# One router product pair for the two tanh chunks, and a later split of Wv

### What does this kernel compute?

```python
xn = layernorm(x)                                   # 8 x 1024 x 512
q, k, v = xn @ Wq.T, xn @ Wk.T, xn @ Wv.T
s = softmax(q @ k.T / sqrt(512)) @ v
flat = xn.reshape(-1, 512)
scores = relu(flat @ W1 + b1) @ W2 + b2             # hidden 256, experts 16
gate = sigmoid(tanh(flat @ Wg1 + bg1) @ Wg2 + bg2)  # hidden 256, one output
top = argmax(softmax(scores * gate))
g = silu(flat * expert_scales[top] + expert_biases[top])
out = x + s * g
```

### Which lines change?

The weights of the two tanh chunks are no longer put into w2s (which shrinks from four slices to three). VectorE multiplies the first tanh chunk with its column of Wg2 and adds the second one, weighted with its own, so that one chunk is left; its high and low part go through one product pair against a slice that has 1.0 in the gate's column. That pair is issued two units after the last h unit instead of one, and the logits of a half are turned one unit later. A bank of an h unit counts as read once ScalarE has evacuated it. GpSimd starts its split of Wv after the third h_lo subtraction instead of only after the normalisation.

```diff
--- before.py
+++ after.py
@@ -60,6 +60,8 @@
     for u, (kind, _, _) in enumerate(units):
         ranks = {"h": h_rank, "s": s_rank}.get(kind, yv_rank)
         ranks[u] = len(ranks) + 1
+    GATE = HC // 2
+    split_rank = {u: units[u][1] * (GATE + 1) + min(units[u][2], GATE) + 1 for u in h_rank if units[u][2] != GATE}
     last_h = [HC - 1, HC + KC + HC - 1]
     first_s = [u for u, (kind, n, c) in enumerate(units) if kind == "s" and c == 0]
     first_v = first_s[0] + NT
@@ -99,7 +101,7 @@
             hs = [sb(f"h_{p}", [P, 2, BANK], F32R, dies) for p in ("hi", "lo")]
         rows = sb("rows", [P, GS, 2 * D], F32)
         with ExitStack() as dies:
-            w2s = sb("w2s", [P, HC, P], F32R, dies)
+            w2s = sb("w2s", [P, HC // 2 + 1, P], F32R, dies)
         most = sb("most", [P, BANK], F32)
         most_wide = sb("most_wide", [P, TH, P], F32)
         w2raw = sb("w2raw", [P, HC, LO], F32)
@@ -189,6 +191,7 @@
 
         unit_full = sem("unit_full")
         act_done = sem("act_done")
+        gate_sum = sem("gate_sum")
         h_hi = sem("h_hi")
         h_lo = sem("h_lo")
         yv_hi = sem("yv_hi")
@@ -314,6 +317,7 @@
             invert_std(2)
             invert_std(3)
 
+            pool.wait_ge(h_lo, GATE + 1)
             pool.wait_ge(normed, NT)
             pool.wait_ge(wv_loaded, 16)
             pool.tensor_copy(wvT[0][:], wv_raw[:]).then_inc(wv_hi, 1)
@@ -371,12 +375,19 @@
                 act.wait_ge(unit_full, u + 1)
                 if kind == "h":
                     r = h_rank[u]
-                    if r > 2:
-                        act.wait_ge(h_lo, r - 2)
+                    freed = n * (GATE + 1) + max(c - 1, 0)
+                    if freed:
+                        act.wait_ge(h_lo, freed)
                     act.activation(h[:, (r - 1) % 2, :], src, ACT.Relu if c < HC // 2 else ACT.Tanh,
                                    bias=bcol[:, c:c + 1]).then_inc(act_done, 1)
+                    if c == GATE:
+                        return
+                    if c == HC - 1:
+                        act.wait_ge(gate_sum, 2 * n + 2)
+                        split_hi(hs[0][:, (split_rank[u] - 1) % 2, :], h[:, 0, :], h_hi)
+                        return
                     act.wait_ge(act_done, r)
-                    split_hi(hs[0][:, (r - 1) % 2, :], h[:, (r - 1) % 2, :], h_hi)
+                    split_hi(hs[0][:, (split_rank[u] - 1) % 2, :], h[:, (r - 1) % 2, :], h_hi)
                 elif kind == "y":
                     split_hi(yT[0][:, c, n * BANK:(n + 1) * BANK], src, yv_hi)
                 elif kind == "s":
@@ -487,8 +498,19 @@
                 src = ps[:, UNIT_BANKS[u % 4], :]
                 if kind == "h":
                     r = h_rank[u]
-                    dve.wait_ge(h_hi, r)
-                    split_lo(hs[1][:, (r - 1) % 2, :], h[:, (r - 1) % 2, :], hs[0][:, (r - 1) % 2, :], h_lo)
+                    if c == GATE:
+                        dve.wait_ge(act_done, r)
+                        dve.tensor_scalar(h[:, 0, :], h[:, 0, :], w2raw[:, c, E:E + 1], None,
+                                          ALU.mult).then_inc(gate_sum, 1)
+                        return
+                    if c == HC - 1:
+                        dve.wait_ge(act_done, r)
+                        dve.wait_ge(gate_sum, 2 * n + 1)
+                        dve.scalar_tensor_tensor(out=h[:, 0, :], in0=h[:, 1, :], scalar=w2raw[:, c, E:E + 1],
+                                                 in1=h[:, 0, :], op0=ALU.mult, op1=ALU.add).then_inc(gate_sum, 1)
+                    slot, src_slot = (split_rank[u] - 1) % 2, 0 if c == HC - 1 else (r - 1) % 2
+                    dve.wait_ge(h_hi, split_rank[u])
+                    split_lo(hs[1][:, slot, :], h[:, src_slot, :], hs[0][:, slot, :], h_lo)
                     return
                 if kind == "s":
                     softmax_max(n, c)
@@ -642,9 +664,10 @@
                 split_lo(A[1][:, v, :], ps[:, v, :], A[0][:, v, :], a_lo)
             dve.wait_ge(w2_loaded, (1 + HC // 2) * 16)
             dve.wait_ge(w2_split, 1)
-            dve.tensor_copy(w2s[:, :, 0:LO], w2raw[:]).then_inc(w2_split, 1)
+            dve.tensor_copy(w2s[:, 0:GATE, 0:LO], w2raw[:, 0:GATE, :]).then_inc(w2_split, 1)
             dve.wait_ge(w2_split, 2)
-            split_lo(w2s[:, :, LO:2 * LO], w2raw[:], w2s[:, :, 0:LO], w2_split)
+            split_lo(w2s[:, 0:GATE, LO:2 * LO], w2raw[:, 0:GATE, :], w2s[:, 0:GATE, 0:LO], w2_split)
+            dve.memset(w2s[:, GATE, E:E + 1].bitcast(F32), 1.0).then_inc(w2_split, 1)
 
             dve.wait_ge(x_loaded[2], 16)
             moments(2)
@@ -669,7 +692,7 @@
                     xt_lo_part(6)
                     xt_lo_part(7)
                 for half in range(NH):
-                    if u == last_h[half] + 1:
+                    if u == last_h[half] + 2:
                         turn_logits(half)
                 if u == last_h[1] + 3:
                     route_scores()
@@ -770,7 +793,7 @@
 
             def unit_read(u):
                 if u in h_rank:
-                    pe.wait_ge(h_lo, h_rank[u])
+                    pe.wait_ge(act_done, h_rank[u])
                 elif u in s_rank:
                     pe.wait_ge(st_copied, s_rank[u])
                 else:
@@ -781,10 +804,11 @@
                 r = h_rank[u]
                 half, c = units[u][1], units[u][2]
                 if r == 1:
-                    pe.wait_ge(w2_split, 3)
-                pe.wait_ge(h_lo, r)
+                    pe.wait_ge(w2_split, 4)
+                pe.wait_ge(h_lo, split_rank[u])
                 for part in range(2):
-                    mm = pe.matmul(ps[:, ROUTER_BANKS[half], :], w2s[:, c, :], hs[part][:, (r - 1) % 2, :],
+                    mm = pe.matmul(ps[:, ROUTER_BANKS[half], :], w2s[:, min(c, GATE), :],
+                                   hs[part][:, (split_rank[u] - 1) % 2, :],
                                    start=(c == 0 and part == 0), stop=(c == HC - 1 and part == 1))
                 if c == HC - 1:
                     mm.then_inc(r_full, 1)
@@ -858,8 +882,10 @@
                 else:
                     mm = products(dst, lambda a, k: xnT[a][:, k, n * P:(n + 1) * P], lambda m, k: wvT[m][:, k, :])
                 mm.then_inc(unit_full, 1)
-                if u and units[u - 1][0] == "h":
+                if u and u - 1 in split_rank and units[u - 1][2] < GATE:
                     w2_products(u - 1)
+                if u - 2 in last_h:
+                    w2_products(u - 2)
                 if u == 4:
                     turn_x(4)
                     turn_x(5)
```

### What did one profiled run look like?

One profiled execution on the slowest core, in us unless ns is written; L12 is line 12 of the kernel. 1 busy time (PEld: TensorE's weight loads), 2 busy tenths in 40 slices (PEclk: granted clock), 3 DMA queues, 4 the chain that ended last, 5 costly groups with the idle time before them and its releaser, 6 DMA issues.

```text
span 189.7 us, 2170 instructions; the slowest of 8 cores (188.1 to 189.7 us)
## 1 busy us (share of the span) xinstructions
PE 179.9 (95%) x828; PEld 148.3 (78%) x828; DVE 122.4 (65%) x218; ACT 68.9 (36%) x116; POOL 52.2 (28%) x43
## 2 busy tenths in 40 slices
PE   6599799969999999999999999999999999999993
PEld 5477588758888888888887888888888888888892
DVE  1578998579312176427778788999543999951341
ACT  3425854333234312213351767743320495000000
POOL 1454924930000000083330265420000099400000
PEclk9879999999999999999999999999999999999999
DMA  4999710000000000049992000392000101021111
GB/s 81 324 305 309 262 53 3 0 0 0 3 0 2 0 0 0 3 118 184 239 246 97 3 0 0 60 301 81 5 0 0 55 0 55 5 111 55 55 55 55
DMA packets 7434, 14.84 MB, mean 78 GB/s; under 512 B 1408, under 2 KB 1920, under 8 KB 7296
## 3 DMA queue, kind: packets, MB, share of 16 engines
q1 hardware_dynamic: 6272, 10.52, 17.6%
q0 software_dynamic: 1152, 4.19, 8.9%
HBM read 12.61 MB, written 2.10 MB: 78 GB/s over the span
## 4 chain that ended last, share of the span: by engine, by line
PE 85%; DVE 7%; DMA 4%; POOL 1%; SPq 1%; ACT 1%; issue 0%
PE ps L717 56%; PE ps L827 23%; DMA xn<-x 4%; DVE xn L476 3%; PE ps L787 2%; DVE h_lo L455 2%; DVE st L465 1%; PE ps L729 1%; POOL rstd L302 1%; PE ps L742 1%; PE ps L802 1%; PE ps L809 0%; PE ps L795 0%; ACT h L376 0%; ACT h_hi L355 0%
## 5 line engine op out<-in xcount | busy, mean ns | idle before, releaser
L827 PE MATMUL ps<-V_hi,PT_hi 128*128 128x512 f32 (+1 forms) x72 | 26.6, 370 | 0.0
L827 PE MATMUL ps<-V_hi,PT_lo 128*128 128x512 f32 (+1 forms) x72 | 26.4, 366 | 0.0
L827 PE MATMUL ps<-V_lo,PT_hi 128*128 128x512 f32 (+1 forms) x72 | 26.3, 366 | 0.0
L717 PE MATMUL ps<-yT_hi,xnT_hi 128*128 128x512 f32 x64 | 25.0, 390 | 0.0
L717 PE MATMUL ps<-yT_hi,xnT_lo 128*128 128x512 f32 x64 | 24.9, 389 | 0.0
L717 PE MATMUL ps<-yT_lo,xnT_hi 128*128 128x512 f32 x64 | 24.9, 389 | 0.0
L327 POOL DMA_INDIRECT rows<-expert_table,expert x8 | 8.6, 1081 | 50.0 <-DVE expert L550 41.1
L340 POOL TENSOR_TENSOR total<-total,st_keys 128x512 f32<-128x512 f32 x12 | 18.7, 1556 | 8.8 <-ACT st_keys L403 7.6
L388 ACT ACTIVATE st_keys<-ps 128x512 f32<-128x512 f32 x16 | 9.6, 598 | 26.4 <-PE ps L717 26.4
L455 DVE TENSOR_TENSOR PT_lo<-st_keys,PT_hi 128x512 fp32r<-128x512 f32 x16 | 18.7, 1184 | 0.0
L455 DVE TENSOR_TENSOR h_lo<-h,h_hi 128x512 fp32r<-128x512 f32 x8 | 8.8, 1103 | 12.6 <-ACT h_hi L355 12.6
(11 more groups left out here) (105 smaller groups left out, 358.0 us busy)
## 6 DMA issues: line engine op xcount, KB each, us to landing
xres<-x SPq DMA_DIRECT2D x1, 2048.0 KB, 10.6
out<-xres SPq DMA_DIRECT2D x7, 256.0 KB, 2.0
wk_raw<-Wk SPq DMA_DIRECT2D x4, 256.0 KB, 6.3
xn<-x SPq DMA_DIRECT2D x2, 512.0 KB, 8.0
w1g_raw<-W1g SPq DMA_DIRECT2D x4, 256.0 KB, 10.1
xn<-x SPq DMA_DIRECT2D x1, 1024.0 KB, 12.0
wv_raw<-WvT SPq DMA_DIRECT2D x1, 1024.0 KB, 11.2
wq_raw<-Wq SPq DMA_DIRECT2D x3, 256.0 KB, 7.1
```

The source lines that it names most:

```text
L717: mm = pe.matmul(dst, stat(a, k), mov(m, k), start=(k == 0 and s == 0), stop=(k == KC - 1 and s == 2))
L827: mm = pe.matmul(dst, PT[n][a][:, c, first:first + P], V[m][:, c, cols], start=(c == 0 and s == 0), stop=(c == NT - 1 and s == 2))
```

### What were the times without the change?

| what | before |
|---|---|
| time, median of 3 runs | 192.27 us (191.57 to 193.01) |
| the profiled execution's own time | 191.46 us |
| its span, slowest core (core 1; cores 188.1 to 189.7) | 189.7 us |
| TensorE (PE) busy | 179.9 us, 95% of the span, 828 matmuls |
| VectorE (DVE) busy | 122.4 us, 65% |
| ScalarE (ACT) busy | 68.9 us, 36% |
| GpSimd (POOL) busy | 52.2 us, 28% |
| chain that ended last | PE 85%, DVE 7%, DMA 4% |
| granted clock of the slowest core | 0.99 |

### What was predicted before the run?

TensorE was taken to bound the kernel from 26 to 80 us; 0.9 + 1.65 = 2.55 us off 192.27 gave 189.7, plus 0.2 us for later logits: 189.9 us, between 189.0 and 191.3.

### What happened to the run time?

The kernel now needs 1.4% less time.

The changed kernel took 189.44 us against 192.25 us for the kernel before in the same runs: ratio 0.9855, 95% interval 0.9826 to 0.9885, so 2.8 us or 1.45% faster. One disturbed run of each kernel, about 10% longer, stands outside the ratio. The profiled execution took 189.51 us, and its slowest core's span went from 189.7 to 187.7 us.

The account below looks back on a forecast made before the run.

Parts of the forecast that it names:

- TensorE bounds the stretch, and what is taken off it comes off the end: From 26 to 80 us TensorE is busy almost without a break, at granted clock 1.0, products 0.22 to 0.23 us apart.
- Four router products fewer are 0.9 us: One router pair less in each half takes four products of 0.23 us, 0.9 us, off TensorE's path.
- The wait is worth 1.65 us and goes whole: Ahead of the first half's last router pair, TensorE's 1.65 us wait for h_lo should vanish entirely.
- The pair later and Wv later together remove the wait: Last pair one unit (2.7 us) later, Wv's split only after its h_lo: the 1.65 us wait should go.
- VectorE's added work, 0.7 us per half, costs nothing: One scaling and one weighted sum less one subtraction, about 0.7 us per half, on an engine idle half the stretch.
- 0.2 us were added for the second half's logits coming a unit later: Second half's logits, a unit later, may push the routing on VectorE: 0.2 us added to the forecast.
- The feared turn: Wv's subtraction stretches two xnT_lo from 0.65 to 3.3 us each; time 194.3 us; slower by over 1% had chance 0.04.

### Why was the prediction right?

The main cause of the measured 2.8 us is a TensorE wait that is gone. In the kernel before, TensorE had to multiply the low part of the first half's last hidden chunk with the router weights, and VectorE's subtraction that makes this part took 3.26 us in place of 0.68, because GpSimd was splitting Wv. The product started 1.88 us after the one ahead of it instead of 0.23. With Wv's split put behind that subtraction, and nothing else changed, the time from the first product of the hidden layer (an h product) to the end, here called the units' time, fell by 1.90 us, of 2.70 us for the whole change; with that router pair moved one unit later alone it fell by 1.86 us. The rest, 0.88 us, comes from four products fewer.

Point by point:

- TensorE bounds the stretch, and what is taken off it comes off the end: right. It stayed at 36.00 us busy in 36 (44 to 80 us) and 50.00 in 50 (80 to 130 us), at a granted clock of 1.0, and nothing was given back there.
- Four router products fewer are 0.9 us: right. Between a kernel with the later Wv split and the later pair but all 16 router products, and the changed one with 12, lie 0.88 us.
- The wait is worth 1.65 us and goes whole: it went whole, but was undersized. It was worth 1.9 us. The 1.65 us were read as one gap between two product starts. The first product after the idle also takes a step of 0.34 us (40.16 to 40.50) in place of 0.23, which is 0.11 more. From the start of the unit ahead of the pair (a y unit, A times xn) to the start of the next one, the kernel before and the one with Wv's split later alone differ by 1.82 us (5.79 and 3.97, mean of the cores). Another 0.07 us had gone by the start of that y unit; on four of the 8 cores of the kernel before, the step inside the third router pair was 0.28 to 0.29 us instead of 0.23, and the rest of the 0.07 us is open. The line of the kernel before that ends the longer step:

```profile
40.50 0.40 PE L787 MATMUL ps<-h_lo,w2s 128*128 128x512 f32 x1
```

- The pair later and Wv later together remove the wait: right, though the prediction gave them as one cause. Either is enough (1.86 and 1.90 us), and both without the fold give no more (1.82 us). The later Wv split earns its place only with the fold (the two tanh chunks added up into one on VectorE), whose weighted sum reads two SBUF tensors: with the split early again, the changed kernel's units took 0.67 us more.
- VectorE's added work, 0.7 us per half, costs nothing: right. The scaling took 0.49 us and the sum 0.75, less one subtraction of 0.69: 0.55 us. With this work and four products fewer the units' time fell by 0.88 us, where the four steps alone make 0.90.
- 0.2 us were added for the second half's logits coming a unit later: this step failed. They cost nothing. In the kernel before, the routing already waited for the low part of the y unit two behind the pair, and the logits' transposes moved into time that VectorE had been idle. The experts were picked at 78.40 us with the units starting at 24.05, against 80.37 with 23.32 before: 54.4 against 57.1 us from the first h product, earlier by the same 2.7 us as the whole change. The lines of VectorE, kernel before and then changed:

```profile
72.39 0.69 DVE L455 TENSOR_TENSOR yT_lo<-ps,yT_hi 128x512 fp32r<-128x512 f32 x1 [1.89 <-ACT yT_hi L355]
80.20 0.17 DVE L550 TENSOR_SCALAR expert<-sm 128x8 uint32<-128x8 f32 x1
```

```profile
70.56 0.69 DVE L466 TENSOR_TENSOR yT_lo<-ps,yT_hi 128x512 fp32r<-128x512 f32 x1
78.23 0.17 DVE L572 TENSOR_SCALAR expert<-sm 128x8 uint32<-128x8 f32 x1
```

- The feared turn, the low part of the transposed x (xnT_lo) stretched by the later Wv split: it did not come. Beside GpSimd's subtraction two xnT_lo took 1.29 us, and 1.28 without. The earlier xnT_lo beside GpSimd's w1g_lo (four in 2.47 us) had told this right.

The two terms sized by what they measured, 0.88 and 1.82 us, sum to the 2.70 us of the units' time. Predicted were 2.35 in all. The wait was sized 0.17 us too small and 0.2 us were added for nothing; both errors went the same way, and the median of 189.44 us lies 0.5 us under the 189.9.

How GpSimd makes VectorE late shows in the ends. In the kernel before, GpSimd's subtraction ended at 39.56 and VectorE's subtraction for the low part of h (h_lo) at 40.11; with the pair moved alone 40.25 and 40.80; in the changed kernel with Wv early again 39.49, and the weighted sum ended at 40.04. Each time VectorE ends 0.55 us after GpSimd, whatever the time it started (36.85, 37.54, 36.41); over the 8 cores of each of the three kernels it is 0.54 to 0.57 us. The third h_lo of the kernel before was held in the same way by GpSimd's cast of Wv, which ended at 34.56; it ended at 35.10:

```profile
32.66 1.90 POOL L319 CAST WvT_hi<-wv_raw 128x2048 fp32r<-128x2048 f32 x1 [1.49 <-DVE xn L476]
33.67 1.43 DVE L455 TENSOR_TENSOR h_lo<-h,h_hi 128x512 fp32r<-128x512 f32 x1 [1.07 <-ACT h_hi L355]
```

GpSimd paid as well: its subtraction, which started at 34.64 while that h_lo was under way, took 4.92 us, against 4.61 in the changed kernel. So these ends show no slowdown in proportion: they are those of an instruction that stands still until GpSimd's is over and then runs at its own pace. The Trainium skill, "SBUF — State Buffer", section "Who interferes with whom", says that a VectorE instruction with two SBUF inputs contends with a GpSimd instruction that reads SBUF, and that whoever has the shared ports keeps them for the whole instruction; the trace agrees. The same section says that a VectorE instruction with at most one SBUF input, outside its two-port modes, does not contend; the 1.29 us for two xnT_lo from PSUM beside the later Wv split agree as well.

### What carries over to other kernels?

A short instruction of VectorE with both inputs in SBUF pays for the rest of a long GpSimd instruction beside it: here 0.68 us became 3.26 because 2.7 us of a 4.9 us one were left when it started. Put GpSimd's long work where VectorE reads from PSUM, if its result isn't due soon. And price removed matmuls by the step between starts (0.23 us here), not by their mean duration on the page (0.39 us), which would have forecast 1.6 us for four; look for the wait that one product has ahead of it before counting products, since here it was worth twice as much as the four.

### What was not expected of the hardware?

- The scaling of one SBUF tensor (0.49 us alone) was held up too: beside GpSimd's 1.90 us cast of Wv, which ended at 34.76, it took 1.81 us and ended at 35.04. So an instruction with one SBUF tensor and a scalar column was not spared. It ended 0.28 us after GpSimd's, and not 0.55; in which mode of VectorE it ran, no row shows.
- The device time carries the preparation's scatter. In the run with Wv's split later alone, the first h product started between 21.56 and 25.16 us over the 8 cores, while the time from there to the end agreed within 0.2 us. Device times alone would have left the fold's 0.9 us and the 0.67 us of the later Wv split open.
